# A fused cross-attention and mixture-of-experts kernel: both roots of a row's norm in one call, and four steps moved in the hand-written order

**Profiler page.** One profiled execution on the slowest core, in us unless ns is written; L12 is line 12 of the kernel. 1 busy time (PEld: TensorE's weight loads), 2 busy tenths in 40 slices (PEclk: granted clock), 3 DMA queues, 4 the chain that ended last, 5 costly groups with the idle time before them and its releaser, 6 DMA issues.

```text
span 1842.9 us, 25539 instructions
## 1 busy us (share of the span) xinstructions
PE 1768.2 (96%) x9460; PEld 873.0 (47%) x9460; DVE 1254.0 (68%) x3010; ACT 684.5 (37%) x1049; POOL 225.3 (12%) x185
## 2 busy tenths in 40 slices
PE   6888999999999999999999999999999999999997
PEld 3443444444444444444444445666665444444443
DVE  7787886767768767777888676787755454545342
ACT  3324332222322322233223354554644434444442
POOL 1010000000101000010001000302122030303011
PEclk9998999999999999999999999999999999999998
DMA  7005342331343323323313357645773464555541
GB/s 278 24 23 148 69 98 69 71 79 35 80 115 69 63 59 67 75 66 67 77 38 69 103 172 200 165 133 156 211 156 109 120 161 115 156 125 144 133 124 23
DMA packets 283994, 195.60 MB, mean 106 GB/s; under 512 B 191378, under 2 KB 238114, under 8 KB 283614
## 3 DMA queue, kind: packets, MB, share of 16 engines
q1 hardware_dynamic: 276702, 177.18, 36.2%
q0 software_dynamic: 7168, 16.78, 4.8%
HBM read 120.52 MB, written 27.26 MB: 80 GB/s over the span
## 4 chain that ended last, share of the span: by engine, by line
PE 77%; DVE 18%; ACT 2%; issue 2%; DMA 1%; POOL 0%; SPq 0%; POOLq 0%; ACTq 0%; DVEq 0%
PE ph L1778 31%; PE py L1813 30%; PE pa L1778 13%; DVE sb_hreg L1616 1%; DVE sb_wp L1381 1%; DVE sb_nwt L1234 1%; DVE sb_nwt L1232 1%; DVE sb_qreg L1272 1%; DVE sb_nwt L1263 1%; DVE sb_nwt L1236 1%; PE py L1778 1%; PE pa L1910 1%; DVE sb_qb_xh L1330 1%; PE py L1971 1%; DVE sb_qb_xh L1328 1%
## 5 line engine op out<-in xcount | busy, mean ns | idle before, releaser
L1813 PE MATMUL py<-sb_w,sb_hreg 128*128 128x512 f16 x2412 | 557.0, 380 | 11.8 <-DVE sb_hreg L1616 11.8
L1778 PE MATMUL ph<-sb_arena,sb_w 128*128 128x512 f16 (+1 forms) x2664 | 562.1, 361 | 1.5 <-DVE sb_wp L1714 1.5
L1616 DVE SCALAR_TENSOR_TENSOR sb_hreg<-sb_hreg 128x512 f16<-128x512 f32 (+1 forms) x304 | 197.7, 650 | 368.5 <-ACT sb_hreg L1172 367.2
L1778 PEld LDWEIGHTS ph<-sb_arena,sb_w 128*128 128x128 f16 x2664 | 259.5, 98 | 271.2 <-issue 2.2
L1813 PEld LDWEIGHTS py<-sb_w,sb_hreg 128*128 128x128 f16 x2412 | 233.2, 98 | 287.8 <-DVE sb_hreg L1616 17.4
L1167 ACT ACTIVATE sb_hreg<-ph,sb_b1m 128x256 f32<-128x256 f32 (+1 forms) x176 | 100.3, 570 | 364.1 <-PE ph L1778 364.0
L1163 ACT ACTIVATE sb_hreg<-ph,sb_b1d 128x512 f32<-128x512 f32 x128 | 87.5, 684 | 283.1 <-PE ph L1778 282.9
L1172 ACT ACTIVATE sb_hreg<-sb_hreg 128x512 f16<-128x512 f32 (+1 forms) x304 | 170.9, 562 | 9.6
L1778 PE MATMUL pa<-sb_wq_wp,sb_xT 128*128 128x512 f16 x768 | 171.3, 379 | 3.2 <-DVE sb_xT L1257 2.5
L1778 PE MATMUL pa<-sb_wq_wp,sb_qreg 128*128 128x512 f16 x672 | 149.6, 379 | 1.3 <-DMA sb_qreg<-sb_wp 1.0
L1813 PE MATMUL py<-sb_wq_wp,sb_hreg 128*128 128x512 f16 x564 | 133.0, 379 | 3.2 <-DVE sb_hreg L1616 3.2
(11 more groups left out here) (261 smaller groups left out, 1643.4 us busy)
## 6 DMA issues: line engine op xcount, KB each, us to landing
sb_wp<-in_L_ffn_W_dram SPq DMA_DIRECT2D x150, 512.0 KB, 4.4
sb_xin<-in_x_dram SPq DMA_DIRECT2D x32, 256.0 KB, 2.7
out_dram<-sb_arena SPq DMA_DIRECT2D x32, 256.0 KB, 2.2
z_scratch<-sb_z SPq DMA_DIRECT2D x29, 256.0 KB, 2.3
sb_z<-in_L_xattn_w_dram SPq DMA_DIRECT2D x12, 256.0 KB, 3.4
sb_rows<-in_L_ffn_b_dram SPq DMA_DIRECT2D x11, 256.0 KB, 5.2
sb_arena<-in_L_xattn_wk_dram SPq DMA_DIRECT2D x4, 512.0 KB, 8.3
sb_arena<-in_L_xattn_wv_dram SPq DMA_DIRECT2D x4, 512.0 KB, 9.7
```

The source lines that it names most:

```text
L1616: STT(hT[:, i, 1, 0:N], gf[:, i, 0:N], HS, hT[:, i, 0, 0:N], ALU.mult, ALU.subtract).then_inc(h_split, 1)
L1778: x = mm(out, lhs(a, k), rhs(b, k), start=(k == 0 and i == 0), stop=(k == n - 1 and i == 2))
L1813: x = mm(py[:, q, :], hT[:, s % 2, a, j * P:(j + 1) * P], w_of(b), start=(s == 0 and i == 0), stop=(s == FT - 1 and i == 2))
```

**Starting point.**

| | us |
|---|---|
| runs of the kernel | 1842.80, 1841.16, 1840.22 (median 1841.16) |
| the profiled execution, its own time | 1844.58 |
| the span of its trace | 1842.9 |
| TensorE busy | 1768.2 (96%) |
| VectorE busy, instructions | 1254.0 (68%), 3010 |
| ScalarE busy | 684.5 (37%) |
| GpSimd busy | 225.3 (12%) |

**Task.**

```python
def xattn(Q, K):                 # Q = layernorm(x), K = ctx
    q, k, v = ln1(Q) @ wq, ln1(K) @ wk, ln1(K) @ wv      # 16 heads of 64
    attn = l2norm(q) @ l2norm(k).T                      # no softmax
    x = Q + (attn @ v) @ wo + bo
    return x + gelu(ln2(x) @ w1 + b1) @ w2 + b2          # 512 -> 2048 -> 512
def ffn(x):                      # x = layernorm(x)
    S = softmax(x @ Wg.T)                                # 8 experts
    # each expert takes its 256 best rows of each batch, applies gelu(. @ W1 + b1) @ W2 + b2,
    # scales them by S and adds them at their rows
x = x + tanh(g_xattn) * xattn(layernorm(x), ctx)
x = x + tanh(g_ffn)   * ffn(layernorm(x))
```

**Change tried.** Five edits.
1. `rsqrt` takes two rounds in place of three, with other constants: a Newton round, then one of a higher order. It is 8 instructions in place of 10. The one-column form in `norm_attention` is 6 in place of 7 from the guess on.
2. The root of the second norm is no longer taken from the first root's result. Both arguments are linear in the variance, so `both_norms` writes them side by side and calls `rsqrt` once. Guess included, a pair's statistics are 10 instructions in place of 25; `x_stats` and `norm_stats` go the same way for the 4 tiles of chunk 0.
3. In `FRONT`, `u0` stands behind `W3`, no longer behind `N3`.
4. In `FRONT`, `W10 W11` stand ahead of `w1 f3`, no longer behind `n0`, and `n0` stands behind `G3`, no longer ahead of `W10`.
5. In each dense stage that has a next chunk, `N` and `Q` of the third tile (2) go from slot 9 to slot 10, that is behind the split of step 6.

```diff
-RSQRT_MAGIC = 1597463007.0
+RSQRT_MAGIC = 1595932665.0
...
 FRONT = ("P0 P1 P2 P3 t0 t1 t2 c0 K0 K1 P4 P5 P6 P7 k0 V0 X0 V1 K2 k1 P8 P9 P10 P11 A0 N1 Q1 V2 k2 B0 C0 b0 "
-         "m0 m1 D0 E0 A1 N2 W0 W1 r0 r1 W2 W3 B1 W4 W5 W6 W7 C1 F0 D1 E1 A2 N3 u0 f0 Q2 B2 C2 F1 G0 D2 E2 A3 m2 f1 Q3 B3 C3 F2 G1 "
-         "D3 E3 m3 f2 w0 W8 W9 F3 G2 w1 f3 n0 W10 W11 W12 W13 W14 W15 G3 w2 w3 w4 w5 a0 r2 r3")
+         "m0 m1 D0 E0 A1 N2 W0 W1 r0 r1 W2 W3 u0 B1 W4 W5 W6 W7 C1 F0 D1 E1 A2 N3 f0 Q2 B2 C2 F1 G0 D2 E2 A3 m2 f1 Q3 B3 C3 F2 G1 "
+         "D3 E3 m3 f2 w0 W8 W9 F3 G2 W10 W11 w1 f3 W12 W13 W14 W15 G3 n0 w2 w3 w4 w5 a0 r2 r3")
...
                 if j in (1, 2) and off == 3:
-                    put(b + off, ("N", g + 1, j + 1), ("Q", g + 1, j + 1))
+                    put(b + off + (j == 1), ("N", g + 1, j + 1), ("Q", g + 1, j + 1))
...
-                for k in range(3):
+                for k in range(2):
                     ch.wait()
                     ch(TT(w, y, y, ALU.mult))
                     ch.wait()
-                    ch(STT(w, w, -0.5, a, ALU.mult, ALU.mult))
+                    ch(STT(w, w, -RSQRT_K, a, ALU.mult, ALU.mult))
                     ch.wait()
-                    ch(STT(out if k == 2 else y, w, 1.5, y, ALU.add, ALU.mult))
+                    if k == 0:
+                        ch(STT(y, w, RSQRT_C, y, ALU.add, ALU.mult))
+                ch(STT(w, w, RSQRT_B1, w, ALU.add, ALU.mult))
+                ch.wait()
...
+                ch(STT(out, w, RSQRT_B2, y, ALU.add, ALU.mult))
                 ch.wait()
...
+            def both_norms(a, b):
+
+                n = b - a
+                ch.wait()
+                ch(TS(nwt[:, 0, 0:n], mv[:, a:b, 1], EPS, None, ALU.add))
+                ch(TS(nwt[:, 0, n:2 * n], mv[:, a:b, 1], (1.0 + EPS) / (XS * XS), EPS * EPS / (XS * XS), ALU.mult,
+                      ALU.add))
+                rsqrt(2 * n, stat[:, 1:3, a:b])
...
-                for k in range(3):
-                    ch.wait()
-                    ch(TS(w, y, a2, y, ALU.mult, ALU.mult))
-                    ch.wait()
-                    ch(TS(stat[:, 7, 0:1] if k == 2 else y, w, 1.5, y, ALU.add, ALU.mult))
+                ch.wait()
+                ch(TS(w, y, a2, y, ALU.mult, ALU.mult))
+                ch.wait()
+                ch(TS(y, w, RSQRT_C, y, ALU.add, ALU.mult))
+                ch.wait()
+                ch(TS(w, y, a2, y, ALU.mult, ALU.mult))
+                ch.wait()
+                ch(TS(w, w, RSQRT_B1, w, ALU.add, ALU.mult))
+                ch.wait()
+                ch(TS(stat[:, 7, 0:1], w, RSQRT_B2, y, ALU.add, ALU.mult))
```

More of the change, by code:

```diff
@@ L33 @@
 P = 128
-RSQRT_MAGIC = 1597463007.0
+RSQRT_MAGIC = 1595932665.0
+RSQRT_C0, RSQRT_C1 = 0.703952253 * 2.38924456, 0.703952253
+RSQRT_S = (0.375 / RSQRT_C1 ** 2) ** (1.0 / 7.0)
+RSQRT_K, RSQRT_C = RSQRT_S * RSQRT_C1, RSQRT_S * RSQRT_C0
+RSQRT_M = RSQRT_K * RSQRT_S ** 2
+RSQRT_B1, RSQRT_B2 = RSQRT_M * 10.0 / 3.0, 5.0 * RSQRT_M ** 2
 EPS = 1e-5
@@ L1283, in row_stats @@
                 ch(v.bn_stats(st[:, j, :], (xs if c == 1 else xin)[:, j, :]))
-            def x_stats():
+            def both_norms(a, b):
+                n = b - a
                 ch.wait()
-                for j in range(4):
-                    ch(v.bn_aggr(mv[:, j, :], st[:, j, :]))
-                ch.wait()
[L1291 to L1296, removed]
-                ch.wait()
[L1298 to L1312, removed]
-                ch(TT(stat[:, 5, a:b], stat[:, 5, a:b], mv[:, a:b, 1], ALU.mult))
-                ch.wait()
-                ch(TS(nwt[:, 0, 0:2], stat[:, 5, a:b], EPS, None, ALU.add))
-                rsqrt(2, stat[:, 6, a:b])
-                ch(STT(stat[:, 2, a:b], stat[:, 1, a:b], XS, stat[:, 6, a:b], ALU.mult, ALU.mult))
-                ch.wait()
+                ch(TS(nwt[:, 0, 0:n], mv[:, a:b, 1], EPS, None, ALU.add))
+                ch(TS(nwt[:, 0, n:2 * n], mv[:, a:b, 1], (1.0 + EPS) / (XS * XS), EPS * EPS / (XS * XS), ALU.mult,
+                      ALU.add))
+                rsqrt(2 * n, stat[:, 1:3, a:b])
             def make_q(c, j):
@@ L1355, in norm_attention @@
                 ch(TS(a, mv2[:, 1:2], EPS, 1.0 / (XS * XS), ALU.add, ALU.mult))
-                ch(TS(a2, mv2[:, 1:2], EPS, -0.5 / (XS * XS), ALU.add, ALU.mult))
+                ch(TS(a2, mv2[:, 1:2], EPS, -RSQRT_K / (XS * XS), ALU.add, ALU.mult))
                 ch.wait()
                 ch(TS(y.bitcast(I32), a.bitcast(I32), -0.5, RSQRT_MAGIC, ALU.mult, ALU.add))
-                for k in range(3):
-                    ch.wait()
-                    ch(TS(w, y, a2, y, ALU.mult, ALU.mult))
-                    ch.wait()
-                    ch(TS(stat[:, 7, 0:1] if k == 2 else y, w, 1.5, y, ALU.add, ALU.mult))
+                ch.wait()
[8 more added lines that the diff above has]
+                ch(TS(stat[:, 7, 0:1], w, RSQRT_B2, y, ALU.add, ALU.mult))
                 ch.wait()
@@ L1544, in event @@
                 elif name == "u":
-                    pair_stats(i[1])
-                elif name == "S":
-                    x_stats()
-                elif name == "s":
-                    norm_stats()
+                    both_norms(2 * i[1], 2 * i[1] + 2)
                 elif name == "N":
@@ L1723, in _ @@
                         row_stats(e[1], j)
-                    x_stats()
-                    norm_stats()
+                    ch.wait()
+                    for j in range(4):
+                        ch(v.bn_aggr(mv[:, j, :], st[:, j, :]))
+                    both_norms(0, 4)
                     if e[1] == 0:
```

2 lines of the change are left out of this document (added).

**Forecast.** TensorE was taken as the bound, with VectorE delaying it only in the prologue and at single dense-stage waits. Gains of 9.4 + 4.0 + 4.8 + 1.9 + 1.3 + 4.6 = 26.0 us off 1841.2 gave 1815, range 1809 to 1825.

**Effect.** Faster: a run takes 1.3% less time than it did.

The changed kernel takes 1817.48 us (median of 4 runs, 1817.13 to 1819.85); the kernel before took 1841.98 (median of 4 runs, three of them those of the table above, 1840.22 to 1846.47). The ratio is 0.9866 (95% interval 0.9852 to 0.988), 24.5 us less. Predicted were 1815 and a range of 1809 to 1825.

What follows compares the result with a forecast made beforehand.

Steps and rivals of the forecast that it cites:

- D2's wait, 5.58 to 0.6, and B3 9.4 us earlier: Prologue, first half: shorter VectorE work ahead of D2 cuts TensorE's wait, clock stays full, B3 at 106.9 against 116.3.
- Second half of the prologue, 4.0 us: From B3 to down(0, 0): the 6.61 us wait ahead of W14 goes, but n0 now delays the first split; 4.0 us gained.
- a clock cost of 0: At hidden(0, 0): 24 products at 7.03 us would still end ahead of the split, so nothing was charged; 2.5 us kept for the range.
- The first rival, the clock ahead of hidden(0, 0): Clock falls and stays at 1.2 GHz for all 24 products: 2.5 us less gained, 1817.5 and up to 1820; chance 0.15.
- The collision with GpSimd, 0.7 us: End of prologue: w2's split meets the GpSimd add that n0 starts, moving the expected time from 155.7 to 156.4.
- Stages 1 to 4, 4.8 us: Dense stages: the 1.21 us wait for the split at step 6's down product goes wholly, 4 x 1.2 us.
- The rival of a replaced wait: Dense stages: another wait, such as F1's transposed q with 0.1 us of slack, replaces the removed one; 1820 to 1828, chance 0.13.
- Stages 0, 5 and 6: 1.9, 1.3 and 4.6: Dense stages: waits on VectorE go, gaining 1.9, 1.3 and 4.6 us; stage 6 includes 1.69 for the clock.
- The weight pieces and SP's queue: Prologue: a0's later transpose stands ahead of ten weight pieces, about 5 us slack left; slower rival 1845 or more, chance 0.03.
- Later stages: Beyond stage 6 only one root is left and it is hidden: 0 us.

Runs made afterwards that it cites:

- changed_again: The changed kernel once more, unaltered, for a second trace: 1818.28 us, ratio 0.9867 to the kernel before.
- slot_only: The kernel before with only N and Q of the third tile moved from slot 9 to slot 10: 1838.75 us, ratio 0.9977.
- before_again: The kernel before, unchanged, for a second trace: 1842.6 us, ratio 1.0001.
- roots_only: The kernel before with only the two root edits, order of the list and slot as before: 1823.68 us, ratio 0.9891.
- w10_undone: The changed kernel with W10, W11 and n0 back in their old places: 1819.31 us, ratio 0.9873 to the kernel before.
- slot_undone: The changed kernel with N and Q of the third tile back in slot 9: 1820.65 us, ratio 0.9876 to the kernel before.
- u0_undone: The changed kernel with u0 behind N3 again: 1818.49 us, ratio 0.9865 to the kernel before.
- idle_work: The changed kernel with unused small TensorE products ahead of three prologue waits, to hold the clock up: 1822.62 us, ratio 0.9884 to the kernel before.
- moves_only: The kernel before with only the three moves (u0; W10, W11 and n0; the third tile's slot), old roots kept: 1834.76 us, ratio 0.9952.

**Why the prediction was right.**

The forecast was a gain of 26.0 us; measured are 24.5 and 25.4, and 27.5 between the two first traces. The places and the reasons were right. That the sum came so near is in part luck: between the two first traces the first half of the prologue gave 1.2 us less than summed, and the stages 2.3 and everything later 0.4 more; and some 4 us of the sum are low clocks of the one execution that was read, which another execution of the same kernel didn't have. Point by point:

**D2's wait, 5.58 to 0.6, and B3 9.4 us earlier.** Right, and 0.6 us too large at full clock. From D0 to D2 the prediction took off 4.92 + 0.31 + 0.42 = 5.65 us; changed_again has 36.77 in place of 42.42, just that, with a wait of 0.48. B3 begins 40.9 us after D0 there in place of 48.5, which with the 1.26 us ahead of D0 makes 8.8. Of the missing 0.6 some 0.45 lies behind D2: a wait for A3's operand that the sum had only in part. The other 0.1 is a slip, 116.3 for B3's old start, which is 116.18 in the earlier trace rows.

```profile
104.22 0.66 PE L1759 MATMUL ph<-sb_ident,sb_qb_xh 128*128 128x128 f32 x4 [0.83 <-DVE sb_arena L1268]
```

In the first trace after, B2's slower clock cost 1.7 us and hid the 0.6 at D2, so D0 to B3 takes 42.0 us, 1.1 more; B3 came 8.2 us earlier there, of which 0.4 lies ahead of k1, where the sum had counted nothing.

**Second half of the prologue, 4.0 us.** The size was right against the trace used, 44.2 to 40.2 us from B3 to down(0, 0), but only about half of it is VectorE's. The step that was incomplete is the one that took the old 7.03 us of the 24 products as given. Without edit 4 this stretch takes 44.2 us in two traces where they took 7.0 (before, slot_only) and 41.9 to 42.3 in three where they took 5.34 (before_again, roots_only, w10_undone). With edit 4 and the short roots it takes 40.2 to 40.3 in the four traces whose 24 products took from 6.75 to 8.20 us (after, changed_again, slot_undone, u0_undone), and in idle_work with 5.34; with the old roots it takes 40.6 (moves_only). So at equal roots edit 4 is worth 1.9 us with the short ones, and 1.3 or 3.6 with the old ones, by what the clock does in the old order. What the prediction gave as the reason for a clock cost of 0, that the split is late anyway, holds in four of the five: there the first split ends 40.25 us after B3 whatever the clock. In the first trace after it ended at 39.6, and the slow products held down(0, 0) until 40.2; there the low clock cost 0.6 us, and that the sum is the same is chance.

**The first rival, the clock ahead of hidden(0, 0).** Its mechanism came true, its price did not. The granted clock was 0.64 over these products, and they took 8.19 us where the forecast had 5.34 or 7.03; the price was 0 or 0.6 us, not 2.5. The Trainium skill ("TensorE: Matmul & The Clock Gate", What's actually happening) has an idle TensorE fall to half clock and come back after sustained work. The waits of 2.86 and 2.32 us with four transposes between agree; that B2's 2.15 us wait brought 7.02 us in one trace and 5.34 in another is more than that statement tells.

**The collision with GpSimd, 0.7 us.** The mechanism was right, the size 1.1, and it goes one of two ways. In changed_again the split of w3 takes 1.76 us in place of 0.69 and GpSimd's addition 1.65 (so too in slot_undone, u0_undone and idle_work, within 0.02 us); in the first trace after, the split takes 0.69 and the addition 4.06:

```profile
141.00 1.76 DVE L1258 SCALAR_TENSOR_TENSOR sb_w<-sb_wg_vals,sb_w 128x512 f16<-128x512 f32 x1
```

```profile
142.50 0.69 DVE L1258 SCALAR_TENSOR_TENSOR sb_w<-sb_wg_vals,sb_w 128x512 f16<-128x512 f32 x1
```

```profile
142.07 4.06 POOL L951 TENSOR_TENSOR sb_qb_xh<-sb_qb_xh,sb_rows 128x512 f32<-128x512 f32 x1 [10.42 <-DVE sb_qb_xh L1308]
```

**Stages 1 to 4, 4.8 us.** 6.4 measured: 1.6 us each, in place of 1.2. The term counted only the listed wait of 1.21; the rest is in idle pieces too small for the list and in overlaps of the modelled matmul ends (TensorE busy 125.45 and 125.12 for the same products). The rival of a replaced wait named the right transfer but not its condition: it decides with the old roots (slot_only), not with the new ones. VectorE's order of arrival in stage 1 is as the prediction had it, the split now ahead of N2:

```profile
317.50 0.69 DVE L1602 SCALAR_TENSOR_TENSOR sb_hreg<-sb_hreg 128x512 f16<-128x512 f32 x1
318.10 0.75 DVE L1313 SCALAR_TENSOR_TENSOR sb_qb_xh<-sb_xin,sb_mv,sb_rows 128x512 f32<-128x512 f32 x1
```

**Stages 0, 5 and 6: 1.9, 1.3 and 4.6.** Measured 1.9, 1.3 and 5.3. In stage 6 no wait and no low clock are left; its length is now 125.27 us, nearly that of the others (125.12). So the term should have been the old length, 130.61, less that of a stage without a wait. But the 1.69 us for the clock in this term belong to the execution that was read: in before_again the stage took 128.94 us with the clock up, and against that it gave 3.7 us.

**Transfers.** The weight pieces and SP's queue did nothing, as argued: in stages 0 to 6 of the changed kernel's first trace the 0.27 us for F2's transposed q is the only listed wait for a transfer. **Later stages** gave 0.4 us (a wait for z's DMA of 1.04 us became 0.27, and one of 0.97 us for a gather came in), which is chance.

Why the median moved by 24.5 and the traces by 27.5: the trace of before is of an execution 3.4 us above its median. Its span is 3.2 us over that of before_again. From B3 to down(0, 0) it loses 2.3 us and in stage 6 1.7, both with the clock low where the other has it up; later 0.4 are lost, and it began its prologue about 1 us sooner. The prediction took 26.0 us, worked out with these low clocks, off a median whose executions need not have them. Between the spans of before_again and changed_again the gain is 25.8 us.

**What to carry to other kernels.**

A chain of tiny dependent instructions is paid by its length far more than by its width (0.20 us each on 128x2, 0.21 on 128x16), so put two independent roots side by side in one call; but count only the links that stand ahead of a wait. Of the 64 us taken from VectorE some 25 came through. Before moving work past a wait, list all that the next product still needs from the same engine: edit 4 removed a wait of 6.3 to 6.6 us and gained 1.3 to 3.6, since most of the VectorE list ahead of the first split is the same in either order. Before a low clock goes into a sum, take a second trace: of the clock terms here two were there in one execution and gone in the next. And an order that is good with short instructions can be poor with long ones (`u0` behind W3), and a move can be worth more ahead of a shortening than behind it (the third tile's slot, 5.7 us by the trace with the old roots and 1.9 with the new), so measure moves and shortenings both ways.
